# Scores of two heads in one matmul: q plain, k kept twice with the other parity's rows at zero

## The chip, the cores and the metric

One Trainium2 chip, of which the kernel uses one core. A core has TensorE (matmul, PE in the profile), VectorE (DVE), ScalarE (ACT), GpSimd (POOL) and SyncE (SP), each with its own in-order stream of instructions, and 16 DMA engines. Streams wait for each other through semaphores. The metric is the device time of one execution in microseconds.

## What is computed

One decoder layer in three parts, each followed by a LayerNorm without weights, on x of 16 sequences x 256 tokens x 256 features, all in float32:

```python
x = layernorm(x + gated_attention(x))      # "gated": two pooled softmaxes over features
x = layernorm(x + cross_attention(x, ctx)) # "cross": ctx has 120 tokens a sequence
h = ln(x, ln1_g, ln1_b)                    # self-attention, 16 heads of 16 features
q = (h @ Wq + bq).reshape(B, S, 16, 16).transpose(0, 2, 1, 3)
k = (h @ Wk + bk).reshape(B, S, 16, 16).transpose(0, 2, 1, 3)
v = (h @ Wv + bv).reshape(B, S, 16, 16).transpose(0, 2, 1, 3)
scores = einsum('bhqd,bhkd->bhqk', q, k) / 16 ** 0.5
attn = softmax(where(causal, scores, -inf))
a = (attn @ v) @ Wo + bo + x
# then a router picks 2 of 8 experts a token (256 -> 1024 -> 256, gelu)
x = layernorm(x + moe(ln(a)) + a)
```

## The kernel before

**Blocks, passes and slots.** The 4096 tokens are worked off in 8 blocks (NBLK) of 512 tokens, that is 4 tiles of 128 tokens and 2 sequences. The front part (about the first 1050 us) is a software pipeline of ten passes: pass `it` does the self-attention of block `it`, the output projection and routing of block `it - 1` (`project`, `route`), the gated part of block `it + 2` (`gated`) and the cross part of block `it + 1` (`cross`), which at its end also makes q, k and v of that block. Then the experts run over the routed tokens. The diff does not touch them.

**Plans.** Each engine's stream is written by generators. `attention` yields 53 times in a pass: these are the slots 0 to 52. Attention step s (12 in a block, NP) has its scores, maxima and exponentials at slot 4s, and its transposes, copies and weighing one step later (`turn(s-1, 0)` at slot 4s+1, `turn(s-1, 1)` at 4s+2, `weigh` at 4s+3 for even s). The other parts yield numbers of steps, from 2 to 36 for project, gated and route (X_STEPS, they use PSUM banks 4 and 5) and from 39 to 66.5 for cross (Y_STEPS, banks 6 and 7). A plan gives to each step the slot through which it must be issued; PLANS has a pair of such lists for each kind of pass. In `one_pass` an engine takes slot by slot the attention's code, then all Y steps due, then all X steps due:

```python
for slot, _ in enumerate(attention(it) if has_attention else no_attention(it)):
    at_y.through(y_through[slot])
    at_x.through(x_through[slot])
```

Passes -2 and -1 use "start" and "second", pass 0 "first", passes 1 to 5 "steady", 6 "no gated", 7 "no cross", 8 "end". There is no other scheduler: all streams are in order as written.

**Steps named below.** 3.25 to 4.5: residual, statistics and normalization ahead of the router (VectorE). 9 and 11: the gated q and k projections (L1134), 13: v. 20 and 20.5: VectorE multiplies the pooled q with k, one half each (L876). 21: TensorE projects the product with Wka (L1151), which waits for both halves. 22: VectorE adds the bias and takes the maximum of these logits (L829). 23: TensorE transposes the product to tokens (L1123), behind L829. 27 to 29.5: sum on GpSimd, statistics, normalization of the gated part. 30 to 36: router. 56 and 56.5: VectorE normalizes the cross part (L498), behind GpSimd's reciprocal root (L589). 57 and 57.5: statistics of the result (L485, L488, L490). 61: q projection, 62: its evictions, 63: k projection, 64: its evictions, 65: v projection, 66: its evictions.

**Scores.** Features lie on partitions: head h of 16 features has half of a group of 32 rows, which it shares with its neighbour of the other parity. A matmul takes row groups of 32. So today ScalarE evicts q twice (`qz`, "q_even_odd"), once with the odd heads' rows scaled by zero and once with the even ones', and k once (`skT`, "self_kT"). For step p, `scores(p)` first writes the causal mask into banks 0 and 1 (L1296), then for each head one matmul with q as the stationary operand (32 x 128) and L keys as the moving one (L1303). L is 128 for the even tiles of a sequence and 256 for the odd ones. The loop alternates between banks 0 and 1, which read different row groups. A block has 4 steps on even tiles, with 8 matmuls each, and 8 on odd tiles, with 4 each, 64 matmuls in all. VectorE takes the maxima (L995), ScalarE the exponentials (L769), TensorE transposes them (L1315), VectorE (L1012) and ScalarE (L777) copy, TensorE weighs the values (L1336). The next step's scores wait for the exponentials.

Of the kernel before, what the change touches and what calls it, by code (L numbers as in the profile page):

```python
# [18 lines left out]
P = 128  # L19
# [40 lines left out]
    "start": ((0, 0, 0, 0, 0, 0, 0, 2, 3, 3, 3, 3, 3, 3, 3, 3, 3, 3, 3, 3, 3, 3, 3, 5, 5, 5, 5, 5, 5, 5, 5, 5,  # L60
# [6 lines left out]
    "second": ((1, 2, 2, 2, 2, 2, 4, 5, 5, 7, 7, 7, 12, 12, 13, 13, 13, 14, 15, 16, 16, 16, 16, 19, 19, 20, 21,  # L67
# [6 lines left out]
    "first": ((1, 1, 1, 1, 1, 1, 1, 1, 1, 1, 1, 3, 3, 3, 5, 9, 9, 9, 10, 11, 12, 13, 14, 15, 18, 20, 21, 21,  # L74
# [6 lines left out]
    "steady": ((0, 0, 0, 0, 0, 3, 6, 6, 10, 10, 11, 11, 12, 12, 13, 14, 14, 14, 16, 17, 17, 18, 18, 18, 20, 21,  # L81
# [1773 lines left out]
```

## Time and profile before

| | |
|---|---|
| median of 3 runs | 1624.23 us (1623.88 to 1626.8) |
| the profiled execution, its own time | 1639.63 us |
| its span, first to last instruction | 1637.8 us |
| TensorE matmul busy | 1382.9 us, 84% |
| VectorE / ScalarE / GpSimd busy | 974.3 / 680.8 / 632.3 us |
| mean granted TensorE clock | 0.89 of full speed |
| score matmuls, L1303 | 1024 entries, 123.6 us busy |

The trace has for each instruction its engine, line, start and duration, and what ended the idle time before it. In a timeline row, "x8" is eight instructions in a row merged, the first number is the start of the first, the second the time to the end of the last. Matmuls are pipelined: a row's end is modelled and overlaps the next row, so what a group takes is read from its start to the next row's start. A float32 matmul of the program stands as two entries (each a weight load and a matmul), except transposes.

### The profile page before, as it was taken

What the parts mean: (1) busy time and instruction counts of PE and PEld (TensorE: products, weight loads), DVE (VectorE), ACT (ScalarE), POOL (GpSimd) and SP (SyncE); (2) the same over time, 40 slices, a digit from 0 to 9 for tenths busy, and PEclk for the clock granted to TensorE, in tenths of its full rate; (3) what the DMA queues carried; (4) which work ended last, traced back from release to release, by engine and by line L of the source; (5) the groups of instructions that cost most, each with busy time, mean ns of one, the idle gap of its engine ahead of it and who ended that gap; (6) DMA issues with size and microseconds to landing.
All of it is one profiled execution on the core that took longest, in us unless ns stands there. A gap on an engine that the chain in (4) does not pass through costs nothing. (4 is left out here: it accounts for less than half of the span.)

```text
span 1637.8 us, 30872 instructions
## 1 busy us (share of the span) xinstructions
PE 1382.9 (84%) x10012; PEld 1144.6 (70%) x10013; DVE 974.3 (59%) x2679; ACT 680.8 (42%) x2051; POOL 632.3 (39%) x545
## 2 busy tenths in 40 slices
PE   4598998999998998999998887239988989898891
PEld 2475676776776866766766564239987989898891
DVE  1446467476476576675665444426765767676674
ACT  1114435444445345354455443123444434444344
POOL 0102014434235235327227455444544445354342
PEclk9798998998998999998999866569999999999996
DMA  4200001000000000001001000242344334334237
GB/s 154 68 7 14 7 2 39 8 14 26 6 13 26 6 13 26 6 13 32 0 1 28 1 27 1 60 105 42 48 90 83 48 47 92 84 48 85 36 48 216
DMA packets 89137, 68.47 MB, mean 42 GB/s; under 512 B 36616, under 2 KB 82312, under 8 KB 89032
## 3 DMA queue, kind: packets, MB, share of 16 engines
q0 software_dynamic: 24768, 21.30, 8.6%
q1 hardware_dynamic: 43128, 33.02, 6.9%
q10 hardware_dynamic: 21184, 13.45, 3.6%
q8 instruction: 28, 0.46, 0.2%
q14 instruction: 29, 0.24, 0.1%
HBM read 44.10 MB, written 24.41 MB: 42 GB/s over the span
## 5 line engine op out<-in xcount | busy, mean ns | idle before, releaser
L159 POOL DMA_INDIRECT lists<-pairs,slot x288 | 282.8, 982 | 118.7 <-issue 94.1
L769 ACT ACTIVATE exp_scores<-ps,negmax_heads 128x256 f32<-128x256 f32 (+1 forms) x512 | 208.2, 427 | 259.3 <-DVE negmax_heads L995 259.3
L1625 ACT ACTIVATE mid<-ps,b_of_expert 128x256 f32<-128x256 f32 x304 | 144.0, 475 | 286.7 <-PE ps L1760 278.3
L995 DVE TENSOR_REDUCE negmax_heads<-ps 128x2 f32<-128x512 f32 (+1 forms) x192 | 123.5, 685 | 206.8 <-PE ps L1303 196.7
L1774 PE MATMUL ps<-w_hi,mid_hi 128*128 128x256 f32 x608 | 180.1, 296 | 27.9 <-DVE mid_lo L1692 24.7
L1774 PE MATMUL ps<-w_lo,mid_hi 128*128 128x256 f32 x608 | 176.3, 290 | 0.0
L1774 PE MATMUL ps<-w_hi,mid_lo 128*128 128x256 f32 x608 | 174.9, 288 | 0.0
L1315 PE MATMUL ps<-ident_sb,exp_scores 128*128 128x128 f32 x768 | 138.5, 310 | 36.0 <-DVE PT L1012 32.5
L1565 POOL DMA_INDIRECT r_rows<-y,list_out x80 | 132.9, 1661 | 70.4 <-issue 55.8
L1558 POOL DMA_INDIRECT h_gathered<-h_rows,list_in x78 | 78.5, 1006 | 210.8 <-DMA list_in<-lists 188.0
L1315 PEld LDWEIGHTS ps<-ident_sb,exp_scores 128*128 128x128 f32 x768 | 101.0, 159 | 83.7 <-issue 32.2
L1690 DVE CAST mid_hi<-mid 128x256 fp32r<-128x256 f32 x304 | 97.9, 322 | 96.0 <-ACT mid L1625 91.1
L1774 PEld LDWEIGHTS ps<-w_hi,mid_hi 128*128 128x128 f32 x608 | 119.5, 197 | 29.9 <-issue 25.0
L1692 DVE TENSOR_TENSOR mid_lo<-mid,mid_hi 128x256 fp32r<-128x256 f32 x304 | 129.6, 426 | 10.4
L1760 PE MATMUL ps<-h_hi,w_hi 128*128 128x256 f32 x608 | 125.1, 288 | 6.3 <-DVE h_lo L1679 3.2
L1760 PE MATMUL ps<-h_lo,w_hi 128*128 128x256 f32 x608 | 125.0, 288 | 0.0
L1760 PE MATMUL ps<-h_hi,w_lo 128*128 128x256 f32 x608 | 123.7, 285 | 0.0
L1303 PE MATMUL ps<-self_kT,q_even_odd 32*128 32x256 f32 (+1 forms) x1024 | 123.6, 373 | 0.0
L589 POOL TENSOR_TENSOR lnc_rstd<-lnc_var_eps,eps_half 128x4 f32<-128x4 f32 x16 | 16.5, 1030 | 272.4 <-DVE lnc_var_eps L490 272.4
L1774 PEld LDWEIGHTS ps<-w_lo,mid_hi 128*128 128x128 f32 x608 | 119.6, 197 | 0.0
L1774 PEld LDWEIGHTS ps<-w_hi,mid_lo 128*128 128x128 f32 x608 | 119.3, 196 | 0.0
L769 ACT ACTIVATION_READ_ACCUMULATOR exp_scores<-ps,negmax_heads 128x1 f32 x512 | 108.3, 212 | 0.0
(206 smaller groups left out, 2862.5 us busy)
## 6 DMA issues: line engine op xcount, KB each, us to landing
raw_weights<-w ACTq DMA_DIRECT2D x24, 256.0 KB
raw_odd<-w ACTq DMA_DIRECT2D x24, 256.0 KB
lists<-pairs,slot POOLq DMA_INDIRECT x288
x_tok<-x SPq DMA_DIRECT2D x8, 512.0 KB, 3.4
h_rows<-h2n_tok SPq DMA_DIRECT2D x8, 512.0 KB
r_rows<-x_plus_a SPq DMA_DIRECT2D x8, 512.0 KB, 4.0
r_tok<-r_rows SPq DMA_DIRECT2D x8, 512.0 KB, 7.5
out<-r_tok SPq DMA_DIRECT2D x8, 512.0 KB, 3.8
```

Of the source, the lines that this page charges most:

```text
L159: pool.indirect_dma_start(lists, bass.IndirectOffsetOnAxis(dst[:, j:j + 1], 0), pairs[:, j, :], None).then_inc(sem, 16)
L769: ins = act.activation(p2[:, s % 2, i, h * L:(h + 1) * L], ps[:, i, h * L:(h + 1) * L], ACT.Exp, bias=nm4[:, s % 2, i, h:h + 1], accum_out ...
L995: dve.tensor_reduce(nm4[:, s % 2, i, 0:n], ps[:, i, :].rearrange("p (h k) -> p h k", h=n), AX.X, ALU.max, negate=True).then_inc(s_nm.sem, 1)
L1303: ins = pe.matmul(ps[:, i, h * L:(h + 1) * L], qz[rows_, head % 2, kc, t * P:(t + 1) * P], skT[rows_, kc, b * S:b * S + L], start=False, s ...
L1315: ins = pe.transpose(ps[:, 2, c * P:(c + 1) * P], p2[:, p % 2, i, c * P:(c + 1) * P], ident[:, :])
L1558: pool.indirect_dma_start(hg[:, h, :], None, h_rows, bass.IndirectOffsetOnAxis(li[:, h, 0:1], 0)).then_inc(hg_in.sem, 16)
L1565: pool.indirect_dma_start(r_rows, bass.IndirectOffsetOnAxis(lis[:, h, 0:1], 0), y[:, h, :], None, compute_op=ALU.add).then_inc(sc_done.sem ...
L1625: act.activation(mid[:, f % RING, :], ps[:, f % RING, 0:TE], ACT.Gelu, bias=b1e[:, j, f:f + 1]).then_inc(mid_sb.sem, 1)
L1690: dve.tensor_copy(midh[:, f % RING, :], mid[:, f % RING, :]).then_inc(mid_hi.sem, 1)
L1692: dve.tensor_tensor(midl[:, f % RING, :], mid[:, f % RING, :], midh[:, f % RING, :].bitcast(F32), ALU.subtract).then_inc(mid_lo.sem, 1)
L1760: ins = pe.matmul(ps[:, f % RING, 0:TE], w[:, kc, fs], h[:, kc, :], start=(i == 0 and kc == 0), stop=(i == 2 and kc == KC - 1))
L1774: ins = pe.matmul(ps[:, 5, h * D:(h + 1) * D], m[:, f % RING, hs], w[:, f, :], start=(f == 0 and i == 0 and h == 0), stop=(f == FT - 1 and ...
```

## The change

q is evicted once per half (`sqT`, "self_qT"), with a constant scale; k is evicted twice per half (`kz`, "k_even_odd"), with the other parity's rows at zero. One matmul then takes plain q of a row group against even and odd k side by side and writes both heads' scores, 2L columns. The q eviction is steps 62 and 62.5 now, the k evictions are 64, 64.25, 64.5 and 64.75. The k projection waits for one eviction per bank (`sqT_sb`), the v projection for two (`kz_sb`). Y_STEPS changes to match, and all seven plans have new slots. Of the steady plan: 3.25 goes from slot 3 to 0; 3.5 from 6 to 5; 5 and 5.5 from 11 to 10; 11 from 20 to 19, 11.25 to 12 from 21 to 19, 12.5 from 22 to 19; 13 and 13.25 from 22 to 21; 20.5 from 35 to 34; 26.5 from 43 to 44; 27 to 28.5 from 44 and 29 to 30.5 from 45 to 47; 31 and 31.5 from 45 to 48. In Y: 41 from 5 to 4; 44 from 12 to 13; 46.5 from 15 to 17; 47 from 18 to 19; 48 from 18 to 20; 51 from 27 to 25; 55 and 55.25 from 33 to 34; 57 and 57.5 from 36 to 35; 58.5 from 38 to 37; 59.5 from 42 to 41; 61 from 45 to 44; 62.5 and 63 from 46 to 47; 63.25 from 49 to 47; 63.5 from 50 to 48; 64 and 64.5 from 50 to 49; 65.5 and 66 from 51 to 52. Steps 20, 21, 22, 23, 56 and 56.5 keep 34, 36, 36, 37, 35 and 35.

The core of the diff (the number lists of the plans are left out):

```diff
@@ -217,8 +215,8 @@
             tri = fb("tri_sb", [P, 3, P])
             mask = fb("mask_sb", [P, 1, P], BF16)
             ones = fb("ones", [P, P])
-            qscale = fb("qscale", [P, 2, KC])
-            qbias = fb("qbias", [P, 2, KC])
+            qbias = fb("qbias", [P, KC])
+            kbias = fb("kbias", [P, 2, KC])
 
             W = {n: mats[:, i] for i, n in enumerate(MATS)}
             col = {n: (lambda kc, i=i: cols[:, i, kc:kc + 1]) for i, n in enumerate(COLS)}
@@ -274,8 +272,8 @@
             hcr = fb("hc_recip", [P, SB])
             hc = fb("hc", [P, SB, KC])
 
-            qz = fb("q_even_odd", [P, 2, KC, BLK])
-            skT = fb("self_kT", [P, KC, BLK])
+            sqT = fb("self_qT", [P, KC, BLK])
+            kz = fb("k_even_odd", [P, 2, KC, BLK])
             VW = 2 * HD
             sv = fb("self_v", [P, TB, H, VW])
             p2 = fb("exp_scores", [P, 2, 2, 512])
@@ -392,9 +390,9 @@
             sq_ps = fsig("self_q_ps", KC)
             sk_ps = fsig("self_k_ps", KC)
             sv_ps = fsig("self_v_ps", HV)
-            skT_sb = fsig("self_kT_sb", KC)
             sv_sb = fsig("self_v_sb", 2 * HV)
-            qz_sb = fsig("qz_sb", 2 * KC)
+            sqT_sb = fsig("self_qT_sb", KC)
+            kz_sb = fsig("kz_sb", 2 * KC)
             NP = sum(2 * (t % 2 + 1) for t in range(TB))
             s_ps = fsig("s_ps", NP)
             s_nm = fsig("s_nm", 2 * NP)
@@ -743,18 +741,23 @@
                     yield from scaled(60, b, shT_ps, Y, chT, "g1", "b1", shT_sb)
                     yield 62
                     for mc in range(KC):
-                        for eo in range(2):
+                        if mc:
+                            yield 62.5
+                        elif not (isinstance(b, int) and b == 0):
+
+                            act.wait_ge(s_ps.sem, s_ps.at(b - 1))
+                        act.wait_ge(sq_ps.sem, sq_ps.at(b, mc + 1))
+                        act.activation(sqT[:, mc, :], ps[:, Y + mc, :], ACT.Identity, bias=qbias[:, mc:mc + 1],
+                                       scale=HD ** -0.5).then_inc(sqT_sb.sem, 1)
+                    yield 64
+                    for mc in range(KC):
+                        for eo, n in enumerate(("even", "odd")):
                             if mc or eo:
-                                yield 62 + (2 * mc + eo) / 4
-                            if mc == 0 and eo == 0 and not (isinstance(b, int) and b == 0):
-
-                                act.wait_ge(s_ps.sem, s_ps.at(b - 1))
+                                yield 64 + (2 * mc + eo) / 4
                             if eo == 0:
-                                act.wait_ge(sq_ps.sem, sq_ps.at(b, mc + 1))
-                            act.activation(qz[:, eo, mc, :], ps[:, Y + mc, :], ACT.Identity, bias=qbias[:, eo, mc:mc + 1],
-                                           scale=qscale[:, eo, mc:mc + 1]).then_inc(qz_sb.sem, 1)
-                    yield 64
-                    yield from shifted(64, b, sk_ps, Y, skT, "fbk", skT_sb)
+                                act.wait_ge(sk_ps.sem, sk_ps.at(b, mc + 1))
+                            act.activation(kz[:, eo, mc, :], ps[:, Y + mc, :], ACT.Identity, bias=kbias[:, eo, mc:mc + 1],
+                                           scale=col[n](mc)).then_inc(kz_sb.sem, 1)
 
                 def attention(it):
                     for s in range(NP + 1):
@@ -811,13 +814,10 @@
                     zeros = slice((1 - odd) * HD, (2 - odd) * HD)
                     dve.memset(sv[:, :, :, :].rearrange("p t (j o) d -> p (t j) o d", o=2)[:, :, odd, zeros], 0.0).then_inc(zeros_set.sem, 1)
                 dve.tensor_copy(identb[:, :], ident[:, :]).then_inc(consts.sem, 1)
-                for eo, n in enumerate(("even", "odd")):
-                    i = COLS.index(n)
-                    dve.tensor_scalar(qscale[:, eo, :], cols[:, i, :], HD ** -0.5, None, ALU.mult).then_inc(consts.sem, 1)
-                dve.wait_ge(consts.sem, 4)
-                for eo in range(2):
-                    for kc in range(KC):
-                        dve.tensor_tensor(qbias[:, eo, kc:kc + 1], qscale[:, eo, kc:kc + 1], col["fbq"](kc), ALU.mult).then_inc(consts.sem, 1)
+                for kc in range(KC):
+                    dve.tensor_scalar(qbias[:, kc:kc + 1], col["fbq"](kc), HD ** -0.5, None, ALU.mult).then_inc(consts.sem, 1)
+                    for eo, n in enumerate(("even", "odd")):
+                        dve.tensor_tensor(kbias[:, eo, kc:kc + 1], col[n](kc), col["fbk"](kc), ALU.mult).then_inc(consts.sem, 1)
 
                 def feature_logits(step, b, n, bias):
                     for t in range(TB):
@@ -1147,7 +1147,7 @@
                                     if t and j == 0 or j == 3:
                                         yield step + t / 4 + (j > 0) / 8
                                     if free and t == 2 * i and j == 0:
-                                        pe.wait_ge(free.sem, free.at(b, i + 1))
+                                        pe.wait_ge(free.sem, free.at(b, free.per // HV * (i + 1)))
                                     ins = pe.matmul(tile_of(bank, t), src[:, kc, t * P:(t + 1) * P], w[:, kc, :],
                                                     start=(j == 0), stop=(j == n - 1))
                         ins.then_inc(done.sem, 1)
@@ -1277,17 +1277,17 @@
                     pe.wait_ge(shT_sb.sem, shT_sb.at(b))
                     yield from weight_rows(61, b, W["fWq"], chT, Y, sq_ps)
                     yield 63
-                    yield from weight_rows(63, b, W["fWk"], chT, Y, sk_ps, qz_sb)
+                    yield from weight_rows(63, b, W["fWk"], chT, Y, sk_ps, sqT_sb)
                     yield 65
-                    yield from token_rows(65, b, lambda t: [(chT, W["fWv"])], Y, sv_ps, skT_sb)
+                    yield from token_rows(65, b, lambda t: [(chT, W["fWv"])], Y, sv_ps, kz_sb)
 
                 def attention(it):
                     def scores(p):
                         t = PAIRS[p][0]
                         b, L = t // 2, P * (t % 2 + 1)
                         if p == 0:
-                            pe.wait_ge(qz_sb.sem, qz_sb.at(it))
-                            pe.wait_ge(skT_sb.sem, skT_sb.at(it))
+                            pe.wait_ge(sqT_sb.sem, sqT_sb.at(it))
+                            pe.wait_ge(kz_sb.sem, kz_sb.at(it))
                         else:
 
                             pe.wait_ge(s_p.sem, s_p.at(it, 2 * p))
@@ -1295,13 +1295,13 @@
                         for i in range(2):
                             pe.matmul(ps[:, i, :].rearrange("p (e k) -> p e k", k=L)[:, :, L - P:L], identb[:, :],
                                       mask[:, 0:1, :].to_broadcast([P, 512 // L, P]), start=True, stop=False, skip_group_check=True)
-                        for h in range(512 // L):
+                        for h in range(0, 512 // L, 2):
                             for i in range(2):
                                 head = heads_of(p, i)[h]
                                 kc, row0 = head // 8, head % 8 // 2 * 2 * HD
                                 rows_ = slice(row0, row0 + 2 * HD)
-                                ins = pe.matmul(ps[:, i, h * L:(h + 1) * L], qz[rows_, head % 2, kc, t * P:(t + 1) * P],
-                                                skT[rows_, kc, b * S:b * S + L], start=False, stop=True, skip_group_check=True)
+                                ins = pe.matmul(ps[:, i, h * L:(h + 2) * L], sqT[rows_, kc, t * P:(t + 1) * P],
+                                                kz[rows_, :, kc, b * S:b * S + L], start=False, stop=True, skip_group_check=True)
                         ins.then_inc(s_ps.sem, 1)
 
                     def turn(p, i):
```

## Rows read from the trace of the kernel before

**Rows 1.** The page's head, and busy time by engine.
```profile
span 1637.8 us, 30872 instructions
...
PE 1382.9 (84%) x10012; PEld 1144.6 (70%) x10013; DVE 974.3 (59%) x2679; ACT 680.8 (42%) x2051; POOL 632.3 (39%) x545
```

**Rows 2.** Windows by pass: length, busy PE, PEld, DVE, ACT, POOL, clock, DMA.
```profile
371.40:491.50 120.10, 111.22 (x778) 83.89 (x777) 74.63 (x209) 54.97 (x195) 46.88 (x42) 0.90 0.07 15
...
609.60:723.20 113.60, 106.05 (x777) 80.16 (x776) 74.89 (x208) 54.98 (x195) 46.76 (x42) 0.94 0.06 16
...
...
933.50:1024.90 91.40, 69.62 (x507) 49.21 (x506) 39.90 (x89) 37.78 (x150) 50.10 (x51) 0.65 0.06 13
```

**Rows 3.** Waits of TensorE in the five steady passes, 256.5 to 838.9.
```profile
PE ps L1315 <- DVE PT L1012: 12.3, 17, 1.5
PE ps L1151 <- DVE hT L876: 10.6, 5, 2.1
```

**Rows 4.** Timeline of TensorE around step 21 of the pass from 491.5.
```profile
570.38 0.38 PE L1185 MATMUL ps<-tri_sb,w_tok 128*128 128x128 f32 x2
...
572.29 1.13 PE L1303 MATMUL ps<-self_kT,q_even_odd 32*128 32x256 f32 x8
575.53 6.68 PE L1151 MATMUL ps<-mats_sb,hT 128*128 128x256 f32 x16 [2.11 <-DVE hT L876]
582.05 0.60 PE L1315 MATMUL ps<-ident_sb,exp_scores 128*128 128x128 f32 x4
...
584.51 0.38 PE L1296 MATMUL ps<-mask_sb,identb 128*128 128x256 bf16 x2
```

**Rows 5.** Timeline of VectorE, the same stretch.
```profile
572.02 0.69 DVE L876 TENSOR_TENSOR hT<-ps,kT 128x512 f32<-128x512 f32 x1
573.35 1.53 DVE L498 TENSOR_SCALAR x_tok<-cross_hn,lnc_mean_var,lnc_rstd 128x256 f32<-128x256 f32 x4 [0.63 <-POOL lnc_rstd L589]
574.80 0.68 DVE L876 TENSOR_TENSOR hT<-ps,kT 128x512 f32<-128x512 f32 x1
575.40 1.27 DVE L995 TENSOR_REDUCE negmax_heads<-ps 128x2 f32<-128x512 f32 x2
...
576.93 1.39 DVE L485 BATCH_NORM_STATS2 lnc_parts<-x_tok 128x6 f32<-128x256 f32 x4
```

**Rows 6.** Windows behind the gap, the longest and the sum of five (the others 3.40).
```profile
574.70:581.50 6.80, 5.96 (x14) 4.74 (x15) 4.85 (x18) 1.93 (x8) 4.97 (x6) 0.50 0.02 1
...
sum 20.40, PE 19.55 PEld 15.55 DVE 17.70 ACT 9.57 POOL 14.38; mean PE 3.91 PEld 3.11 DVE 3.54 ACT 1.91 POOL 2.88
```

**Rows 7.** TensorE at full clock: score groups, and full-height matmuls; by source and timeline.
```profile
L1303 PE MATMUL ps<-self_kT,q_even_odd x1024: 270/374/792, 142.3 to 1011.8; 32*128 32x128 f32 x86, 32*128 32x256 f32 x85
...
519.20 1.13 PE L1303 MATMUL ps<-self_kT,q_even_odd 32*128 32x256 f32 x8
520.26 1.12 PE L1134 MATMUL ps<-hT,mats_sb 128*128 128x512 f32 x2
...
536.50 1.16 PE L1303 MATMUL ps<-self_kT,q_even_odd 32*128 32x128 f32 x16
537.59 0.70 PE L1254 MATMUL ps<-AT,ctx_tok 120*128 120x256 f32 x2
...
560.20 1.03 PE L1151 MATMUL ps<-mats_sb,hqT 128*128 128x256 f32 x4
561.07 1.03 PE L1151 MATMUL ps<-mats_sb,x_hqT 128*128 128x256 f32 x4
```

**Rows 8.** The same groups at half clock, timeline.
```profile
966.96 2.08 PE L1303 MATMUL ps<-self_kT,q_even_odd 32*128 32x256 f32 x8
968.97 1.11 PE L1315 MATMUL ps<-ident_sb,exp_scores 128*128 128x128 f32 x4
```

**Rows 9.** ScalarE's evictions of q and k, groups by line and form.
```profile
L754 ACT ACTIVATE q_even_odd<-ps,qbias,qscale 128x512 f32<-128x512 f32 x20 | 14.6, 791 | 0.0
...
L691 ACT ACTIVATE self_kT<-ps,cols_sb 128x512 f32<-128x512 f32 x6 | 4.1, 684 | 1.6 <-PE ps L1134 1.6
```

More of the change, by code:

```diff
@@ L53 @@
            53, 53.25, 53.5, 54, 54.125, 54.25, 54.375, 54.5, 54.625, 54.75, 54.875, 55, 55.25, 55.5, 55.75, 56,
[2 rows of a table removed]
[2 rows of a table added]
 PLANS = {
-    "start": ((0, 0, 0, 0, 0, 0, 0, 2, 3, 3, 3, 3, 3, 3, 3, 3, 3, 3, 3, 3, 3, 3, 3, 5, 5, 5, 5, 5, 5, 5, 5, 5,
[6 rows of a table removed]
-    "second": ((1, 2, 2, 2, 2, 2, 4, 5, 5, 7, 7, 7, 12, 12, 13, 13, 13, 14, 15, 16, 16, 16, 16, 19, 19, 20, 21,
[6 rows of a table removed]
-    "first": ((1, 1, 1, 1, 1, 1, 1, 1, 1, 1, 1, 3, 3, 3, 5, 9, 9, 9, 10, 11, 12, 13, 14, 15, 18, 20, 21, 21,
[6 rows of a table removed]
-    "steady": ((0, 0, 0, 0, 0, 3, 6, 6, 10, 10, 11, 11, 12, 12, 13, 14, 14, 14, 16, 17, 17, 18, 18, 18, 20, 21,
[20 rows of a table removed]
-    "end": ((0, 0, 0, 1, 1, 1, 1, 1, 1, 1, 1, 1, 1, 1, 1, 1, 1, 1, 1, 1, 1, 3, 4, 5, 6, 6, 9, 12, 13, 13, 14,
[6 rows of a table removed]
+    "start": ((0, 0, 0, 0, 0, 0, 0, 0, 0, 0, 0, 0, 3, 3, 3, 3, 3, 3, 3, 3, 3, 3, 3, 3, 3, 3, 3, 3, 3, 3, 3, 3,
[5 rows of a table added]
+    "second": ((1, 2, 2, 4, 4, 4, 4, 4, 4, 4, 4, 4, 10, 11, 13, 13, 13, 14, 14, 16, 16, 16, 16, 21, 21, 21, 21,
[6 rows of a table added]
+    "first": ((2, 2, 2, 2, 2, 2, 2, 2, 2, 2, 2, 2, 3, 3, 5, 9, 9, 10, 11, 12, 13, 14, 15, 15, 17, 21, 21, 21,
[6 rows of a table added]
+    "steady": ((0, 0, 0, 0, 0, 0, 5, 6, 10, 10, 10, 10, 12, 12, 13, 13, 14, 14, 17, 17, 17, 18, 18, 19, 19, 19,
[20 rows of a table added]
+    "end": ((0, 0, 0, 0, 0, 1, 1, 1, 1, 1, 1, 1, 1, 3, 3, 3, 3, 3, 3, 5, 5, 8, 8, 8, 8, 8, 9, 9, 9, 9, 9, 9, 9,
[5 rows of a table added]
 }
```

90 rows, old and new, of tables (PLANS, Y_STEPS) are left out of this document.

## The prediction

> **What bounds the kernel now.** I read the page's busy table first, to see which engine could matter. TensorE is busy 84% of the span, no other compute engine over 59% [rows 1]. Next I cut the front part into its passes: a pass is one run of the 53 slots, and the five passes on the "steady" plan take 113.6 to 120.1 us each, with TensorE busy for 106 to 111 of them [rows 2]. So a steady pass is nearly full of TensorE work, and time can be won there in three ways only: less TensorE work, fewer idle gaps, more of the pass at the full clock. The last pass with attention is different: 91.4 us, TensorE busy 69.6, granted clock 0.65 [rows 2]; there the chain of one attention step (scores, maximum, exponentials, transposes) sets the pace. The experts, which follow, are not touched by the diff.
>
> Then I asked what TensorE waits for over the five steady passes. It is little: 12.3 us for VectorE's copies of transposed scores, and 10.6 us in five waits for VectorE's product at L876; no other wait is longer [rows 3]. The 10.6 us are one place that comes back in each pass, 2.11 us long. At slot 36 TensorE has issued the scores and stands before the Wka projection (step 21) [rows 4], which needs both halves of the product of step 20. VectorE has done the first half at 572.7, then waits for the reciprocal root and normalizes until 574.9, and only then makes the second half (574.80 to 575.48) [rows 5]. The input of that half was ready at 570.8 [rows 4]. Each time the granted clock falls to half, the 1.2 GHz level, right behind the gap: 6.8 us in the pass shown and 3.4 in each of the four others, 20.4 us in all [rows 6].
>
> **The change part by part: the score matmuls.** The program's score matmuls go from 64 to 32 per block, the trace's entries from 1024 to 512 (one matmul stands there as two) [rows 7], each with twice the columns. The streamed columns are the same, so the question is whether today's time is columns or something per instruction. Eight entries of 256 columns take from 519.20 to the next operation's start at 520.26, 1.06 us; sixteen of 128 columns from 536.50 to 537.59, 1.09 us [rows 7]. The same columns in twice the instructions cost 0.03 us more. Four full-height entries of 256 columns take 0.87 us (560.20 to 561.07), 0.217 each, so eight in turn would be 1.73; the scores' 1.06 means that the two row groups (banks 0 and 1) run side by side, and that the weight loads are under them [rows 7]. An entry of 512 columns is then 2 x 0.217 = 0.43 us.
> The even tiles (L = 128, 4 steps a block, 32 in all) turn into exactly the shape that the odd ones have today, eight entries of 256 columns: 1.09 to 1.06, 32 x 0.03 = -1.0 us. The odd tiles (64 steps) turn into four entries of 512, a form that the trace lacks for a row group. Two pairs side by side at 0.43 are 0.86; the rest of today's 1.06 (1.06 - 4 x 0.217 = 0.19) lies around the group and stays: 1.05, 64 x 0.01 = -0.6 us. At half clock both of today's forms take 2.01 us [rows 8], and nothing is won. Bounds: 0, and -2 us. I take -1.5 us. Worse would be if the two groups stopped overlapping (a rival below).
> The Trainium skill, TensorEngine Tiling (Array Packing), Instruction Overhead, says that each matmul has about 60 cycles of overhead. By that, an estimate, 256 fewer side-by-side pairs at 25 ns would give 6.4 us. The 0.03 us between 16 and 8 entries speaks against it: that is about 8 ns for each pair saved, where the matmul is already long enough to cover it.
>
> **The evictions.** ScalarE today evicts q four times at 791 ns (L754, scale and bias by column) and k twice at 684 ns (L691, bias alone). Afterwards q has two with a constant scale, nearest row L691's 684, and k has four with scale and bias by column like L754. 4 x 0.79 + 2 x 0.68 = 4.53 us both before and after [rows 9]: nothing. What moves is the wait. K's projection waits for one eviction of its bank, no longer two, and V's for two, no longer one: 0.7 us earlier there and 0.7 later here. Both are covered by TensorE's queue: between K's first matmuls and V's stand the other half of K (8 entries of 512 at 0.43 are 3.4 us for both halves) and, in the steady plan, router work. If the cover were gone, it is at most 0.7 us at each of 8 blocks, 5.6 us. Scores of the next block wait for the k evictions, but V's second half waits for them ahead of the scores, so no wait is new there. The constants at the start: six tiny VectorE operations before, six after, while the inputs and weights are still being loaded: nothing either.
>
> **The plans.** This is the larger part. Every step of all seven plans may move, and each engine follows its own order. In the steady plan I compared slot by slot. Step 20.5, the second half of L876, goes from slot 35 to 34. Slot 35 is where the waiting normalization (56, 56.5) stands, so the product now comes before it: 572.7 + 0.68 = 573.4, which is when TensorE is through with the scores (575.53 - 2.11). The gap closes; up to 2.11 x 5 = 10.6 us. If the clock then stays up, half of the 20.4 us comes back too, 10.2 us: together 20.8 us at the most.
> Against it: steps 57 and 57.5 (statistics of x_tok) also go from 36 to 35, ahead of the maximum for step 9. That is 1.39 + 0.36 + 0.17, about 1.9 us, which delays L995 from 575.4 to about 576.9 (the 0.7 us freed ahead of it help), and with it L829 at slot 36: to 578.5, both halves and the small negation done at 580.0. TensorE at full clock would finish Wka at 573.4 + 16 x 0.217 = 576.9 and one turn at 577.3, then wait for L829 before L1123 until 579.2 (1.9 us), and again for the copy L1012 until 580.8 (0.4 us), then start the mask of step 10 at about 581.3. Before it is at 584.51 [rows 4]: 3.2 us earlier in this pass, less where the clock fell for 3.4 us only (1.5), and less again if the new waits pull the clock down. I take 2 us a pass, 10 us, between 0 and 20.8.
> K's projection (11.25 to 12.5, slots 20 to 22) goes to slot 19, V's first (13) from 22 to 21, steps 27 to 31.5 later by one to three slots to 47 and 48, q and k of the cross branch earlier by one or two. I price these at nothing: they are filler where TensorE has no gap today [rows 3], and where filler is moved the queue behind it is still full. If that cover is gone, a step of the score chain is late by one K half, 1.7 us. The plans of the other six passes move at least as much (in "no cross", which has no cross part, most listed Y slots are used by no step), with no gap that I can tie to a moved step: 0, with 5 us either way. SP's queue and the DMAs issue the same transfers.
>
> **Sum.** -1.5 - 10 + 0 = -11.5 us on the profiled execution's own 1639.6 (span 1637.8 and 1.8 around it). That one lies 15.4 us, 1%, over the median of the runs, 1624.2; the front part is the same in both, so the sum stands: 1612.7, say 1612.5 us.
>
> **The rivals.**
> 1. The gap only moves. TensorE's 2.1 us become the 1.9 + 0.4 at L1123 and L1012, the clock falls as often, and only the matmuls' 1.5 us are left: 1622.7. For it: the VectorE chain is in order and keeps its length. Against: today part of that wait lies under a half-clock Wka (16 entries in 6.5 us [rows 4]).
> 2. Everything comes back, and the clock stays up: 1624.2 - 1.5 - 20.8 = 1602.
> 3. Slower: step 57 ahead of the maximum. If the new waits of 2.3 us take the place of 2.11 and the clock is down for two stretches of 3.4 us where it was one, each pass pays 0.2 + 1.7 = 1.9 us: +9.5 - 1.5 = 1632. It decides once TensorE's work after the scores of step 9 ends before the exponentials of it do; today it has 9 us of it (575.5 to 584.5) against exponentials that end at about 578. In the steady pass that speaks against it; a like shift in a pass with less filler would act the same.
> 4. The two row groups no longer run side by side with 512 columns: 96 steps at 1.73 + 0.19 instead of 1.06, +0.86 each, +83 us, 1707. For it only that the form is new; against it that q still sits in two row groups and the order still alternates between banks. The Trainium skill, TensorE: Matmul & The Clock Gate, Part 3, has four row tiles of 512 columns measured at 3.07 times one, which speaks against it too; no run here shows that form yet.
>
> **How the numbers follow.** A change of 0.2% is 3.2 us, about what a measurement of this kernel can tell. Forecast (1607 to 1619): 0.42. Rival 2 and what lies near it: 0.12. Rival 1, within 3.2 us of 1624.2: 0.22. Rival 3: 0.21. Rival 4: 0.03. Faster 0.54, same 0.22, slower 0.24. The range from 1600 to 1631 takes in rivals 1 and 2 and most of 3; below it lies little, above it about 0.12. The likeliest case's own range is 1607 to 1619.
>
> **What the changed kernel's profile would show.** L1303 with 512 entries, of 256 and of 512 columns, and the next operation 1.05 us after the first of a group: right. 1.9 us: rival 4. No gap ahead of Wka at L1151, L876 twice in a row ahead of L498: the gap's part is right. A gap before L1123 or a longer one before L1012 in its place, with PEclk at 0.50 around it: rival 1 or 3. Steady passes of 112 to 116 us: forecast. The prediction is wrong if the six other passes or the steady ones' other slots move by more than 5 us, which I could not price from rows.

## The result and the profile after

The changed kernel took 1597.09 us (median of 4 runs, 1596.02 to 1599.28), the kernel before beside it 1624.68 us (4 runs, 1623.88 to 1626.8). The ratio on record is 0.9838, 95% interval 0.9813 to 0.9863. The medians lie 27.6 us apart, and 1597.09 us is below the prediction's range of 1600 to 1631.

The head of the page after answers to [rows 1]. TensorE's share of the span went up. The busy times of the other engines are the same within 2 us, in a span that is 40 us shorter.

```profile
span 1597.4 us, 29848 instructions
PE 1367.9 (86%) x9500; PEld 1094.5 (69%) x9501; DVE 976.2 (61%) x2679; ACT 679.8 (43%) x2051; POOL 632.9 (40%) x545
```

Windows by pass of the changed kernel, with the columns of [rows 2]: the five steady passes, and last the pass on the "no gated" plan.

```profile
251.50:363.60 112.10, 107.38 (x714) 75.94 (x713) 73.66 (x208) 55.01 (x195) 46.97 (x42) 0.92 0.07 18
363.60:477.70 114.10, 109.05 (x713) 77.51 (x712) 74.52 (x210) 54.94 (x195) 46.81 (x42) 0.91 0.07 16
477.70:588.80 111.10, 105.85 (x713) 75.45 (x712) 75.01 (x210) 54.95 (x195) 46.89 (x42) 0.94 0.06 17
588.80:700.30 111.50, 106.11 (x714) 75.30 (x713) 75.11 (x210) 54.94 (x195) 46.88 (x42) 0.94 0.08 17
700.30:810.70 110.40, 104.23 (x714) 74.17 (x713) 75.13 (x210) 55.03 (x195) 46.80 (x42) 0.95 0.05 12
810.70:909.90 99.20, 87.66 (x598) 60.11 (x597) 55.80 (x149) 47.51 (x172) 48.75 (x48) 0.85 0.07 12
```

The steady passes sum to 559.2 us, where they were 582.4: 23.2 us less. The "no gated" pass is 4.6 us longer (94.6 before), with 30.7 us at the half clock instead of 13.7. The steady passes start 5.0 us earlier (251.5, 256.5 before), but so they do in matmul_alone below, with the slots of before (251.4). The experts took 545.1 us instead of 556.4, but the diff does not touch them: kernels with the same experts code show 545 to 557 us, with 64 to 86 us of it at the half clock. So nothing shows that these 11 us are the change's, and the 40 us between the two spans overstates it.

TensorE's waits in the steady passes answer to [rows 3]:

```profile
PE ps L1315 <- DVE PT L1012: 14.3, 20, 1.5
PE ps L1296 <- ACT exp_scores L772: 5.4, 5, 1.1
PE ps L1336 <- issue: 3.7, 5, 0.7
PE ps L1123 <- DVE max L829: 1.5, 5, 0.3
```

The 10.6 us before L1151 for L876 are gone. What came in their place before L1123 is 0.31 us a pass, not 1.9. The timeline of TensorE (the columns as in [rows 4]) shows the spot:

```profile
556.10 1.13 PE L1303 MATMUL ps<-k_even_odd,self_qT 32*128 32x512 f32 x4
557.15 3.72 PE L1151 MATMUL ps<-mats_sb,hT 128*128 128x256 f32 x16
560.71 0.60 PE L1315 MATMUL ps<-ident_sb,exp_scores 128*128 128x128 f32 x4
561.62 1.34 PE L1123 MATMUL ps<-ident_sb,hT 128*128 128x128 f32 x8 [0.31 <-DVE max L829]
563.13 0.66 PE L1315 MATMUL ps<-ident_sb,exp_scores 128*128 128x128 f32 x4 [0.17 <-DVE PT L1012]
563.63 0.38 PE L1296 MATMUL ps<-mask_sb,identb 128*128 128x256 bf16 x2
```

From the scores to the next mask it is 7.53 us (556.10 to 563.63); before, it was 12.22 (572.29 to 584.51, [rows 4]). Wka follows the scores with no gap and takes 3.56 us (557.15 to 560.71), at the full clock, where it took 6.52. The window over it, which answers to [rows 6], has 1.00 where there was 0.50:

```profile
557.00:563.80 6.80, 6.29 (x36) 4.88 (x34) 6.59 (x26) 3.24 (x13) 3.42 (x4) 1.00 0.01 0
```

Why the new wait is so short is on VectorE. First the kernel before, ahead of [rows 5], a stretch that the prediction did not use:

```profile
565.76 0.68 DVE L956 TENSOR_TENSOR cross_hn<-ps,x_bias 128x512 f32<-128x512 f32 x1
567.82 0.69 DVE L956 TENSOR_TENSOR cross_hn<-ps,x_bias 128x512 f32<-128x512 f32 x1 [1.38 <-PE ps L1151]
568.62 0.75 DVE L485 BATCH_NORM_STATS2 lnc_parts<-cross_hn 128x6 f32<-128x256 f32 x2
569.29 1.73 DVE L1018 RECIPROCAL rsum_heads<-sum_heads 128x256 f32<-128x256 f32 x1
570.94 0.69 DVE L485 BATCH_NORM_STATS2 lnc_parts<-cross_hn 128x6 f32<-128x256 f32 x2
```

Then the changed kernel:

```profile
549.57 1.74 DVE L1018 RECIPROCAL rsum_heads<-sum_heads 128x256 f32<-128x256 f32 x1
551.23 1.22 DVE L956 TENSOR_TENSOR cross_hn<-ps,x_bias 128x512 f32<-128x512 f32 x2
552.55 1.41 DVE L483 BATCH_NORM_STATS2 lnc_parts<-cross_hn 128x6 f32<-128x256 f32 x4
553.88 0.37 DVE L486 BATCH_NORM_AGGREGATE lnc_mean_var<-lnc_parts 128x2 f32<-128x6 f32 x4
554.28 0.17 DVE L488 TENSOR_SCALAR lnc_var_eps<-lnc_mean_var 128x4 f32<-128x4 f32 x1
554.36 1.29 DVE L876 TENSOR_TENSOR hT<-ps,kT 128x512 f32<-128x512 f32 x2
555.68 1.54 DVE L496 TENSOR_SCALAR x_tok<-cross_hn,lnc_mean_var,lnc_rstd 128x256 f32<-128x256 f32 x4
557.33 0.75 DVE L483 BATCH_NORM_STATS2 lnc_parts<-x_tok 128x6 f32<-128x256 f32 x2
558.00 1.27 DVE L995 TENSOR_REDUCE negmax_heads<-ps 128x2 f32<-128x512 f32 x2
```

Before, VectorE stood 1.38 us in front of the second half of L956 (step 55.25), while the reciprocal L1018 (1.73 us), whose input was there, waited behind it. The plan now puts steps 55, 55.25 and 55.5 into slot 34, behind the reciprocal. (The list in The change has the first two and leaves out 55.5; it also has 57.5 with 57, while in the plans only 57 goes from 36 to 35 and 57.5 stays at 36.) VectorE does the reciprocal while TensorE finishes, does not wait at L956, and everything behind is earlier. It makes both halves of L876 in a row (20.5, slot 35 to 34) and normalizes straight after them; the 0.63 us for GpSimd [rows 5] are gone too.

The score matmuls, by the start of the group and of the next row in the timeline: four entries of 512 columns take 1.05 (557.15 - 556.10, above), eight of 256 take 1.06, and at half clock four of 512 take 2.00.

```profile
497.33 2.08 PE L1303 MATMUL ps<-k_even_odd,self_qT 32*128 32x512 f32 x4
499.33 0.90 PE L1315 MATMUL ps<-ident_sb,exp_scores 128*128 128x128 f32 x3
...
522.20 1.13 PE L1303 MATMUL ps<-k_even_odd,self_qT 32*128 32x256 f32 x8
523.26 1.13 PE L1254 MATMUL ps<-AT,ctx_tok 120*128 120x256 f32 x4
```

### The profile page after: what moved, and what is told of

Its sections match the earlier page's. It is cut to its first block and busy times, and to the rows that moved or that the text cites. A ratio compares the mean times of both kernels' runs of the same rounds, so it can differ in the third digit from the quotient of the medians.

```text
span 1597.4 us, 29848 instructions
## 1 busy us (share of the span) xinstructions
PE 1367.9 (86%) x9500; PEld 1094.5 (69%) x9501; DVE 976.2 (61%) x2679; ACT 679.8 (43%) x2051; POOL 632.9 (40%) x545
## 5 line engine op out<-in xcount | busy, mean ns | idle before, releaser
L1315 PE MATMUL ps<-ident_sb,exp_scores 128*128 128x128 f32 x768 | 139.9, 312 | 35.2 <-DVE PT L1012 30.3
L1303 PE MATMUL ps<-k_even_odd,self_qT 32*128 32x512 f32 (+1 forms) x512 | 125.4, 589 | 0.0
```

What stands on the lines that cost most here:

```text
L1303: ins = pe.matmul(ps[:, i, h * L:(h + 2) * L], sqT[rows_, kc, t * P:(t + 1) * P], kz[rows_, :, kc, b * S:b * S + L], start=False, stop=Tru ...
L1315: ins = pe.transpose(ps[:, 2, c * P:(c + 1) * P], p2[:, p % 2, i, c * P:(c + 1) * P], ident[:, :])
```

## The experiments

Sixteen runs, five rounds each, in four groups that each shared one chip and its executions of the kernel before; after_again and changed_third repeat the changed kernel, plans_alone_again repeats plans_alone. The ratio is that of the record, with its interval; it differs from the quotient of the two medians by up to 0.002. "Steady" is the five steady passes of the one profiled execution in us, "half" their time at the half clock, "idle" that without a matmul. Half-clock time away from the gap before Wka is between 68 and 85 us in these kernels, so half of that spread, up to 8.5 us, lies in "steady" without being the gap's.

| kernel | time | kernel before | ratio, 95% interval | steady | half | idle |
|---|---|---|---|---|---|---|
| before | | | 1 | 582.4 | 99.1 | 37.9 |
| changed | 1597.09 | 1624.68 | 0.9838 [0.9813, 0.9863] | 559.2 | 75.2 | 26.6 |
| matmul_alone | 1624.49 | 1623.22 | 1.0002 [0.9989, 1.0014] | 579.2 | 95.7 | 36.2 |
| plans_alone | 1608.04 | 1623.22 | 0.9887 [0.9863, 0.9912] | 559.4 | 71.8 | 26.7 |
| step_20_5_alone | 1613.99 | 1623.22 | 0.9951 [0.9921, 0.9981] | 566.5 | 71.7 | 34.0 |
| step_20_5_back | 1623.20 | 1623.22 | 0.9987 [0.9967, 1.0006] | 576.6 | 95.7 | 35.2 |
| after_again | 1601.30 | 1625.79 | 0.9863 [0.9824, 0.9902] | 557.3 | 68.4 | 27.6 |
| steady_plan_alone | 1601.25 | 1625.79 | 0.9849 [0.9810, 0.9887] | 557.4 | 68.4 | 28.1 |
| old_no_gated | 1603.46 | 1625.79 | 0.9858 [0.9820, 0.9897] | 557.7 | 68.3 | 28.1 |
| stats_early | 1599.85 | 1625.79 | 0.9835 [0.9799, 0.9871] | 557.3 | 68.3 | 27.7 |
| two_moves | 1604.70 | 1621.30 | 0.9895 [0.9852, 0.9937] | 561.8 | 75.2 | 27.1 |
| step_55_alone | 1606.98 | 1621.30 | 0.9899 [0.9865, 0.9932] | 565.5 | 85.3 | 27.6 |
| fill_start | 1609.79 | 1621.30 | 0.9922 [0.9892, 0.9953] | 562.5 | 68.3 | 31.6 |
| fill_start_b | 1606.39 | 1621.30 | 0.9905 [0.9872, 0.9938] | 562.9 | 68.3 | 29.3 |
| changed_third | 1611.29 | 1630.84 | 0.9876 [0.9856, 0.9897] | 559.5 | 75.2 | 27.1 |
| plans_alone_again | 1618.61 | 1630.84 | 0.9920 [0.9898, 0.9943] | 560.8 | 78.7 | 25.8 |
| two_moves_new_form | 1610.80 | 1630.84 | 0.9884 [0.9864, 0.9904] | 561.8 | 78.6 | 26.3 |
| old_steady | 1630.87 | 1630.84 | 1.0003 [0.9987, 1.0018] | 579.7 | 92.3 | 37.7 |

In the profiles of these kernels, line numbers are lower by some 40; each line is named below by what it does.

**The two halves of the change.** matmul_alone is the changed kernel with the plans of before; plans_alone is the kernel before with the new plans.

```diff
 # matmul_alone: the four k evictions take the slots of the two (64, 64.5)
-    "steady": (new slots)
+    "steady": (slots of before)
 # plans_alone: the four q evictions take the slots of the two (62, 62.5)
```

> The changed kernel's matmuls and evictions with the slots of the plans before (the new step 64.25 takes the slot of 64, 64.75 that of 64.5). Theory (the plans did it, the matmul form is worth 1.5 us): 1623 us, between 1619 and 1627, the 2.11 us gap before Wka at L1151 is still there in each steady pass. Rival (the new form did it): within 4 us of 1597. A score step takes 1.05 us at full clock in both cases.

> The kernel before, with its 64 score matmuls a block, and the new plans (62.25 takes the slot of 62, 62.75 that of 62.5). Theory: 1599 us, between 1595 and 1604, without the gap before Wka. Rival (the new form did it): 1620 or more. If both the form and the plans matter only together, both this run and the matmuls alone stay above 1615.

The form of the scores alone changes nothing, the plans alone give 1.1%; plans_alone lies 4 us above the range that was expected, which the last group comes back to. TensorE's waits in the steady passes of matmul_alone keep the gap before Wka [rows 3] whole (the first row), and add one, of the V projection for the two k evictions, 0.3 us a pass (the second; both projections are written by one helper, L1111 here):

```profile
PE ps L1111 <- DVE hT L836: 10.6, 5, 2.1
...
PE ps L1111 <- ACT k_even_odd L719: 1.5, 5, 0.3
```

**Step 20.5 alone, and back.** step_20_5_alone is the kernel before with one number changed; step_20_5_back the changed kernel with the same number as it was.

```diff
 # step_20_5_alone, "steady", step 20.5
-35
+34
 # step_20_5_back, "steady", step 20.5
-34
+35
```

> The kernel before with one number changed: in the steady plan step 20.5 goes from slot 35 to 34, for all engines. Theory (this gap and the half clock behind it are most of the gain in the steady passes): 5 x 2.1 us of gap and 10 us of half clock back, 1604 to 1612, about 1607. Rival (the wait only moves to L1123 and L1012): 1620 to 1625. Rival (the gain is spread over many moved steps): 1614 to 1619.

> The changed kernel with step 20.5 of the steady plan back at slot 35. Theory: the 2.1 us gap comes back in five passes, with 1.7 us or more of half clock each: 1612 to 1618, about 1615. Rival (other steps carry the gain): 1597 to 1603.

The waits in step_20_5_alone (the line of step 23, behind the maximum):

```profile
PE ps L1081 <- DVE max L787: 7.8, 5, 1.6
```

So with this move and without the move of step 55 the gap does move on, to 1.56 us a pass, near the 1.9 that the prediction worked out for the changed kernel. Idle time falls by 3.9 us only (37.9 to 34.0). But no half clock follows the new gap, and the steady passes are 15.9 us shorter in the profile; the runs say 0.9951, about 8 us, with the profiled execution (span 1606.9) below their median of 1613.99. That median lies 2 us above the range expected, at the edge of the rival's by which many moves share the gain. In step_20_5_back TensorE stands before Wka again, and nearly all of the gain is lost, 5 us more than the range expected:

```profile
563.12 1.13 PE L1263 MATMUL ps<-k_even_odd,self_qT 32*128 32x512 f32 x4
565.74 5.32 PE L1111 MATMUL ps<-mats_sb,hT 128*128 128x256 f32 x16 [1.49 <-DVE hT L836]
```

The gap is 1.49 us and not the 2.1 expected: the move of step 55 is still there, but step 57 (0.75 us of statistics, slot 35) now stands ahead of the second half of the product.

**Which plan.** after_again is the changed kernel; steady_plan_alone has its steady plan and the other six as before; old_no_gated has only the "no gated" plan as before; old_steady has only the steady one as before.

```diff
 PLANS = {
-    "steady": (new slots)
+    "steady": (slots of before)      # old_steady
-    "no gated": (new slots)
+    "no gated": (slots of before)    # old_no_gated
```

> The changed kernel as it is, on the same chip as the three runs beside it. All theories: 1597 us, 1594 to 1602; its steady passes sum to 559 us, and each shows under 6.5 us of TensorE idle.

> The changed kernel with the new steady plan and the six other plans as before. Theory (the five steady passes carry the gain, and the new no gated plan loses 4 us): steady passes at 559 us, the pass after them at 94 to 96 us, 1593 to 1600, about 1596. Rival (the other plans carry part): 1602 or more.

> The changed kernel with the no gated plan of before only. Theory (that pass is 99.2 us with 30.7 at half clock, and was 94.6 with 13.7): 3 to 5 us faster than the changed kernel beside it, 1593. Rival (its half clock is a phase of the clock and not the plan's): within 1.5 us of it.

> The changed kernel with only its steady plan as before; the six other plans are the new ones. Theory that the steady plan carries the gain: within 4 us of the kernel before, ratio 0.998 to 1.0, steady passes 579 us, the wait of the matmuls of the square of h for the plain copies back at 2.1 us each. Rival, that the other plans have a part: 5 us or more below it.

The steady plan alone gives all of it (1601.25 us beside 1601.30), and with it as before nothing is left. That old_no_gated would be 3 to 5 us faster did not come true: 1603.46 us, the same within the intervals. With the slots of before the pass is shorter and what follows longer: 95.5 us and, up to the routing's last matmul, 119.8, against 97.1 and 114.3 in after_again.

**The statistics.** The prediction read steps 57 and 57.5 as both moved ahead of the maximum; only 57 is. stats_early moves 57.5 too.

```diff
 # stats_early, "steady", step 57.5
-36
+35
```

> The changed kernel with step 57.5 (the other two statistics of x_tok and their aggregation, 1.2 us) at slot 35 too, ahead of the maxima of step 9, which is what the prediction took the change to do. Theory (VectorE's order sets a new wait): gap before L1123 from 0.3 to between 1.2 and 1.9 us in each steady pass, and with the half clock that may follow 5 to 17 us slower than the changed kernel beside it, 1608. Rival (the wait is covered): within 2 us of it.

The rival held: it costs nothing that can be measured (1599.85 us beside 1601.30), and the wait before step 23 stays at 0.3 us a pass. The misreading is not the cause.

**The move of step 55.** two_moves is the kernel before with step 20.5 in slot 34 and 55, 55.25, 55.5 in slot 34; step_55_alone has the second of these alone.

```diff
 # "steady", steps 55, 55.25, 55.5 (both kernels)
-33, 33, 33
+34, 34, 34
 # "steady", step 20.5 (two_moves)
-35
+34
```

> The kernel before with two moves in the steady plan: step 20.5 from slot 35 to 34, and steps 55, 55.25 and 55.5 (bias of the cross output on VectorE, L956, and the first statistics) from 33 to 34, behind the reciprocal L1018. Theory (these two are the gain of the steady passes; the second takes away the 1.56 us wait before L1123 that 20.5 alone leaves): wait before L1123 0.3 us, steady passes 110.5 to 112, their sum 556 to 562, time 1602 to 1608. Rival (the rest of the new steady plan is needed): passes of 112.5 and 1612 or more.

> The kernel before with only steps 55, 55.25 and 55.5 of the steady plan from slot 33 to 34. Theory: VectorE's chain is 1.4 us ahead, but the second half of L876 still stands behind the normalization: the gap before Wka falls from 2.11 to 0.7 to 1.5 us, half clock still follows in most passes, 1617 to 1623. Rival (the gap is gone with this alone): 1610 or less.

step_55_alone, without touching step 20.5, was expected to keep the half clock behind the gap in most passes, at 1617 to 1623 us. The median is 1606.98, and no half clock follows the gap in any of the five passes. Of the 2.11 us before Wka it leaves 0.64:

```profile
PE ps L1109 <- DVE hT L834: 3.2, 5, 0.6
```

and with both moves the wait before step 23 is 0.3 us as in the changed kernel:

```profile
PE ps L1081 <- DVE max L787: 1.3, 5, 0.3
```

Together they bring the steady passes to 561.8 us, all but 2.6 of the changed kernel's gain there. Each alone brings 16 to 17 of its 23 us: they are not additive, since either one takes the half clock behind the gap away. In the runs the move of step 55 alone does as much as both (0.9899 and 0.9895), step 20.5 alone less (0.9951, in another group).

**An attempt to win more.** fill_start puts the matmuls of steps 44 and 44.5 (cross part, slot 13) to slots 9 and 10 of the steady pass, where TensorE also has gaps; fill_start_b puts both to slot 9.

```diff
 # fill_start (fill_start_b), "steady", steps 44 and 44.5
-13, 13
+9, 10   # fill_start_b: 9, 9
```

> The changed kernel with the similarity matmuls of the cross part (L1231, 2.05 us) in the steady plan from slot 13 to 9 and 10, into the gaps of TensorE before L1315 (1.0 to 1.5 us) and L1336 (0.73) at the start of each pass. Theory (a gap costs itself and the half clock behind it): gaps filled, 2 us a pass and up to 3.4 of half clock, 5 to 20 us faster than the changed kernel: 1580 to 1593. Rival (the score chain sets these slots and the matmuls delay it as much): 1597 to 1603.

> The same with both halves of the similarity matmuls at slot 9. Theory: the first gap is filled, the second stays: 1583 to 1596. Rival: 1597 to 1605.

Neither reaches the ratio of the changed kernel, which was run in the other groups (0.9838 to 0.9876). Their idle time in the steady passes is 31.6 and 29.3 us, not below the changed kernel's 26.6. The wait only changes its place, to the transposes of the normalized tokens, up to 4 us long in fill_start:

```profile
PE ps L1072 <- DVE hn_tok L456: 16.9, 5, 4.0
```

**Whether the form adds to the plans.**

```diff
 # two_moves_new_form: matmul_alone with the edits of two_moves
```

> The changed kernel as it is, a third time, to be compared with the next three on one chip. Both theories: 1598 to 1602 us, ratio 0.984 to 0.987; steady passes 557 to 560 us together, 27 us of them with TensorE idle.

> The kernel before with the new plans, the score matmuls in their old form. Theory that the form is worth only its 1 to 2 us: 2 us or less above the changed kernel beside it. Rival, that the form adds to the plans' gain: 5 to 8 us above it, as the two stood in different jobs (0.9887 against 0.9838 and 0.9863).

> The new form of the scores with the plans of before, and of the plans' changes only two in the steady pass: step 20.5 from slot 35 to 34, steps 55, 55.25 and 55.5 from 33 to 34. Theory that these two carry the gain: within 3 us of the changed kernel. Rival, that the rest of the steady plan has a part: 5 us or more above it, as with the old form (1604.7).

In the new form the two moves of the steady plan carry the whole gain, as far as the runs can tell: two_moves_new_form, with all other slots as before, stands 0.5 us beside the changed kernel on the same chip (1610.80 and 1611.29). This is the closest test of the cause, and it came out as its theory said.

For the old form with all new plans the rival gained ground. On one chip the changed kernel is 7.3 us below plans_alone_again (1611.29 against 1618.61; intervals 0.9856 to 0.9897 and 0.9898 to 0.9943), though with the old plans the form is worth nothing. The steady passes differ by 1.3 us only. The profiles differ most in the "no gated" pass; first plans_alone_again, then changed_third:

```profile
815.10:918.70 103.60, 91.33 (x661) 67.74 (x660) 56.38 (x149) 47.66 (x172) 49.07 (x48) 0.82 0.06 12
```

```profile
811.70:910.90 99.20, 87.64 (x597) 60.06 (x596) 55.83 (x149) 47.59 (x172) 48.74 (x48) 0.85 0.08 12
```

4.4 us, with 37.5 us at the half clock against 30.7; plans_alone and the changed kernel stand at 102.8 and 99.2 in the same way. With the "no gated" plan of before the pass takes 93.8 to 96.7 us in the profiled executions of either form. So the form's share appears with that plan, and the pass has 6.8 us more at the half clock; no run isolates it, and what makes the clock lower there stays open. With the two moves and the plans of before otherwise, the form adds nothing that can be told: 0.9884 for two_moves_new_form, 0.9895 for two_moves in another group.

## Why the prediction missed

**The matmul form** (predicted -1.5 us): right. 1.05 and 1.06 us a group were forecast and measured; at half clock 2.00 against 2.01 [rows 8]; alone 1.0002. The row groups stay side by side, rival 4 is out. The sentence from the Trainium skill (TensorEngine Tiling (Array Packing), Instruction Overhead), by which 6.4 us would have come, does not hold here as a cost added to each matmul: the groups' time changed by 0.03 and 0.01 us when their entries were halved.

**The evictions** (predicted 0): right. k_even_odd takes 780 ns and self_qT 690, 4 x 0.78 + 2 x 0.69 = 4.50 us a block against 4.53. Of the 0.7 us that V's wait could cost, 0.3 a pass shows in matmul_alone; in the changed kernel, with step 64 one slot earlier, no such wait shows in the steady passes.

**The plans** (predicted -10 us, 2 a pass, between 0 and 20.8): the step that failed, measured at about -20 us. The gap before Wka closed, and the half clock behind it went, in 5 of 5 passes, as the top of the bounds had it. Against it stood the new waits, "1.9 us" and "0.4 us", by which I took about half of the upper bound. In the changed kernel they are 0.31 and 0.17. The 1.9 was right for the move of step 20.5 alone (1.56 measured); what I left out is the move of 55, 55.25 and 55.5 from slot 33 to 34. I looked only at what the moved product and statistics push back, not at what VectorE waits for ahead of them. The 1.38 us of waiting with a 1.73 us reciprocal ready behind it stood in the trace of before, 4 to 6 us ahead of the rows that I used. My sum also took step 57.5 to be ahead of the maximum; stats_early shows that this order costs nothing in the changed kernel.

**The size in the steady passes.** From before to after, idle time fell by 11.3 us (37.9 to 26.6) and time at the half clock by 23.9 (99.1 to 75.2). Half of 23.9 is 12.0; together 23.3, for 23.2 measured. The place at step 21 has most of it: 10.6 us of wait became 1.5 before L1123, and the 20.4 us at the half clock behind it [rows 6] are gone, 19.3 us in all; the other 4 us are spread. Length less idle less half of the half-clock time is 495 us in both. The upper bound of 20.8 was thus about right: some 3 us of the 23.2 are this execution's of before, as old_steady, with the gap whole, has 579.7. Against old_steady, the changed kernel beside it is 20.2 us shorter there and 19.6 us in the runs (1630.87 against 1611.29).

**The other plans** (predicted 0, 5 us either way): right within that, together. The six are new in old_steady, which has 1.0003, and old in steady_plan_alone, which has 0.9849 beside after_again's 0.9863. Single passes move by about as much as the 5 us: the "no gated" one is 4.6 us longer.

**The rivals.** Rival 2, everything comes back, 1602 us and the chance of 0.12, was the case; after_again measured 1601.3. Rival 1, the gap only moves, fits the single move of step 20.5 in its place, yet not in its effect, since the clock stayed up. Rival 3 did not come: step 57 ahead of the maximum costs nothing once the chain ahead of it is 1.4 us earlier. The 1597.09 of the first comparison lies 5 us below rival 2; the three comparisons of the changed kernel give ratios of 0.9838, 0.9863 and 0.9876, on 1624.2 us 1598 to 1604, so a part of that is the measurement's.

## What to carry to other kernels

When a plan moves many steps, price a step that moves in front of another one and also the step that moves out of an in-order engine's way: look for a wait on that engine with ready work behind it, some microseconds ahead of the gap. A slot that delays a step can be the gain. And where a gap is followed by a stretch at the half clock, its closing is worth the gap and half of that stretch; here that made 11 us of idle time into 20.

## What the runs showed of the hardware

**A gap's length does not tell whether the clock falls.** The gap of 2.1 us before Wka was followed by 3.4 or 6.8 us at the half clock, the 1.2 GHz level, in all five steady passes of the kernel before and of matmul_alone, but by none in the fourth of old_steady, where Wka took 3.6 us:

```profile
683.42 1.13 PE L1263 MATMUL ps<-k_even_odd,self_qT 32*128 32x512 f32 x4
686.67 3.72 PE L1111 MATMUL ps<-mats_sb,hT 128*128 128x256 f32 x16 [2.12 <-DVE hT L836]
690.22 0.60 PE L1275 MATMUL ps<-ident_sb,exp_scores 128*128 128x128 f32 x4
```

The gap of 1.5 us before Wka in step_20_5_back was followed by 3.4 us of it in four passes and by none in the first. The 1.56 us before step 23 in step_20_5_alone, with Wka and a turn at the full clock just done, were followed by none in 5 of 5. What decides stays open. One of these five:

```profile
567.13 0.60 PE L1273 MATMUL ps<-ident_sb,exp_scores 128*128 128x128 f32 x4
569.29 1.02 PE L1081 MATMUL ps<-ident_sb,hT 128*128 128x128 f32 x5 [1.56 <-DVE max L787]
```

Its window, 566.0 to 572.8, has the granted clock at 1.00 with TensorE busy for 4.98 us of 6.80:

```profile
566.00:572.80 6.80, 4.98 (x33) 3.39 (x31) 6.56 (x27) 4.21 (x17) 5.38 (x6) 1.00 0.02 1
```

**Two matmuls of 512 columns in different row groups run side by side** like those of 128 and 256: 1.05 us for four entries, where four in turn would be about 1.7 (twice the 0.87 of four full-height entries of 256 columns [rows 7]).
